# Fewer warm-up matmuls ahead of the first block, and none behind the landing of its x

**Profile.** How to read it: one execution, slowest core, us unless ns; L and a number is a source line. 1 busy time by engine, 2 the same in 40 slices (tenths; PEclk the granted TensorE clock), 3 DMA queues, 4 the chain that set the end, 5 groups by cost and what they waited for, 6 DMA issues and landing times.

```text
span 112.4 us, 1343 instructions; the slowest of 8 cores (111.1 to 112.4 us)
## 1 busy us (share of the span) xinstructions
PE 105.5 (94%) x484; PEld 87.0 (77%) x484; DVE 53.7 (48%) x69; ACT 39.5 (35%) x37; POOL 9.3 (8%) x8
## 2 busy tenths in 40 slices
PE   4999999999999999999999999999999999999910
PEld 3678888888888888888888888888888888888900
DVE  0239766419670778086836170808000222267961
ACT  4323356066605680636542425150000222212350
POOL 0000000000000009993000000000000000000000
PEclk9999999999999999999999999999999999999995
DMA  1999999999999999999999300000000000000225
GB/s 31 217 269 303 327 337 306 341 356 312 345 335 292 284 391 300 289 332 353 338 332 338 122 0 0 6 0 0 0 0 0 0 0 0 0 6 0 93 93 187
DMA packets 5382, 20.33 MB, mean 181 GB/s; under 512 B 512, under 2 KB 640, under 8 KB 3840
## 3 DMA queue, kind: packets, MB, share of 16 engines
q1 hardware_dynamic: 5376, 20.25, 56.2%
HBM read 19.20 MB, written 1.05 MB: 180 GB/s over the span
## 4 chain that ended last, share of the span: by engine, by line
PE 94%; DVE 2%; issue 1%; DVEq 0%
PE agg L383 23%; PE agg L382 23%; PE agg L381 23%; PE acc L395 5%; PE agg L405 3%; PE agg L408 3%; PE agg L411 3%; PE acc L382 3%; PE acc L383 3%; PE acc L381 3%; PE acc L398 1%; DVE normal L372 0%; DVE std L330 0%; DVE zeros L261 0%; DVE rstd L335 0%
## 5 line engine op out<-in xcount | busy, mean ns | idle before, releaser
L277 DVE TENSOR_TENSOR lo<-raw,hi 128x2048 fp32r<-128x2048 f32 (+1 forms) x16 | 32.6, 2037 | 29.7 <-ACT hi L227 29.7
L381 PE MATMUL agg<-hi 128*128 128x512 f32 x112 | 43.6, 389 | 0.0
L383 PE MATMUL agg<-hi,lo 128*128 128x512 f32 x112 | 43.6, 389 | 0.0
L382 PE MATMUL agg<-lo,hi 128*128 128x512 f32 x112 | 43.6, 389 | 0.0
L227 ACT ACTIVATE hi<-raw 128x2048 fp32r<-128x2048 f32 (+1 forms) x16 | 27.3, 1704 | 35.1 <-DMA raw<-operands 20.6
L382 PEld LDWEIGHTS agg<-lo,hi 128*128 128x128 f32 x112 | 21.0, 188 | 4.4
L381 PEld LDWEIGHTS agg<-hi 128*128 128x128 f32 x112 | 21.0, 188 | 4.3
L383 PEld LDWEIGHTS agg<-hi,lo 128*128 128x128 f32 x112 | 21.0, 188 | 4.3
L209 POOL TENSOR_TENSOR residual<-residual,bias_all 128x512 f32<-128x512 f32 x4 | 9.1, 2316 | 41.6 <-DMA residual<-x_rows 41.6
L289 DVE TENSOR_TENSOR agg_lo<-agg,agg_hi 128x512 fp32r<-128x512 f32 x4 | 2.8, 692 | 16.1 <-ACT agg_hi L242 16.1
L242 ACT ACTIVATE agg_hi<-agg 128x512 fp32r<-128x512 f32 x4 | 2.4, 597 | 18.1 <-PE agg L383 18.1
(11 more groups left out here) (45 smaller groups left out, 52.9 us busy)
## 6 DMA issues: line engine op xcount, KB each, us to landing
raw<-operands SPq DMA_DIRECT2D x12, 1024.0 KB, 19.2
raw<-operands SPq DMA_DIRECT2D x8, 256.0 KB, 5.8
raw<-operands SPq DMA_DIRECT2D x4, 512.0 KB, 9.9
w_raw<-weight SPq DMA_DIRECT2D x1, 1024.0 KB, 21.3
residual<-x_rows SPq DMA_DIRECT2D x1, 1024.0 KB, 23.1
out<-normal SPq DMA_DIRECT2D x4, 256.0 KB, 2.0
bias_all<-bias SPq DMA_DIRECT2D x1, 256.0 KB, 20.7
eye_raw<-identity SPq DMA_DIRECT2D x1, 64.0 KB, 20.6
```

The source lines that it names most:

```text
L277: nc.vector.tensor_tensor(lo[:, part], raw[:, source], hi[:, part].bitcast(FP32), ALU.subtract).then_inc(lo_ready, 1)
L381: nc.tensor.matmul(target, left_hi, right_hi, start=start, stop=False)
L382: nc.tensor.matmul(target, left_hi, right_lo, start=False, stop=False)
L383: return nc.tensor.matmul(target, left_lo, right_hi, start=False, stop=stop)
```

**Old kernel.**

| what | value |
|---|---|
| median of 3 runs | 113.78 us |
| the profiled execution | 113.92 us, span 112.4 us (111.1 to 112.4 on the 8 cores) |
| busy TensorE, VectorE, ScalarE (core 2) | 105.5, 53.7, 39.5 us |
| chain that ended last | PE 94% |
| waits of TensorE, core 2, up to 60 us | 1.6 us, for the zeros |

**Computes.**

```python
support = jnp.matmul(x, weight)        # x 4096x512, weight 512x512
output = jnp.matmul(adj, support)      # adj 4096x4096
y = x + (output + bias)
return (y - mean(y)) / sqrt(var(y) + 1e-5)   # over the 512 features, float32
```

**Change tried.** The first group of warm-up matmuls has 17 instead of 28. The wait for x of block 0 and the 10 matmuls behind it are gone.

```diff
@@ -46,8 +46,7 @@
 WEIGHT_AFTER = 12
 RESIDUAL_AFTER = 15
 WARM_COLUMNS = 256
-WARM_UP = 28
-WARM_AFTER_X = 10
+WARM_UP = 17
 PAIR = FEATURES + ROWS
@@ -393,9 +392,6 @@
             pe.wait_ge(zeros_ready, 1)
             for _ in range(WARM_UP):
                 nc.tensor.matmul(acc[:, 0, 0:WARM_COLUMNS], zeros[:, 0:P], zeros[:], start=True, stop=True)
-            pe.wait_ge(opening_x_landed[0], DMA)
-            for _ in range(WARM_AFTER_X):
-                nc.tensor.matmul(acc[:, 0, 0:WARM_COLUMNS], zeros[:, 0:P], zeros[:], start=True, stop=True)
```

**After the run.** Faster: a run takes 1.1% less time than it did.

The kernel takes 112.70 us (median of 4 runs, 112.35 to 112.80) instead of 113.84 (4 runs, 113.47 to 113.93). The ratio is 0.9888, with a 95% interval of 0.9868 to 0.9908, so it is 1.1 us faster. The profiled execution took 112.80 us.

The account below looks back on a forecast made before the run. TensorE's queue was taken as the bound. Block 0 starting 3.2 us earlier, less 1.1 for half speed and with block 1 awaiting adj, left the slowest core 1.7 us: 112.1 us, range 111.6 to 113.4.

Parts of the forecast that it names:

- The queue sets the end, until data are missing: On all cores: TensorE's queue binds, each span about 103.9 us more than its first real matmul's start; starting earlier shortens it.
- Block 0 starts at 5.3 us on the core that was slowest: Head of core 2: seventeen warm-ups end at about 5.3 us, adj is copied by 5.21, so block 0 starts there, not 8.53.
- Half speed in block 0 gives back 1.1 us: In block 0: 2.2 us of real work runs at 1.2 GHz, giving back 1.1 of the 3.2 us; it ends near 9.1.
- Block 1 can't start before its adj is there: Start of block 1: adj copied at 8.63 us on core 2, 9.53 on core 6; gains about 2.2 and 1.8 us.
- Nothing gives the gain back: Behind block 1's start: transfers are well ahead of TensorE, so no gain is lost; the slowest core should gain 1.7 us.
- The clock holds through the idle time: Between blocks 0 and 1: a core already fast idles about 1 us, and its granted clock was expected to hold.
- The way to slower that the prediction named: Gaps at 5.3 and 9 us delay one core's clock rise beyond 12 us, ending near 114.3 us; slower given 0.07.

**Why the prediction was right, and where its sizes were off.**

Forecast were 112.1 us and a gain of 1.7; measured are 112.70 and 1.1, inside the range.

**The main cause.** The kernel got faster because real matmuls stood in TensorE's queue behind 38 warm-ups whose operands had been ready for 2.0 to 3.3 us (hi of adj of block 0 copied by 4.9 to 6.0, first real matmul at 7.23 to 8.53). The gain ends where block 1 has to wait for its adj tile. On seven of eight cores block 1 now starts 0.14 or 0.15 us behind the end of that tile's copy, up to 9.90 us; on the slowest core before it started at 11.37. That the tile holds the changed kernel, and did not hold the old one, was shown by making it ready 1.0 us later with extra copies on VectorE: the changed kernel went from 112.8 to 115.12 us, the kernel before stayed at 113.93 against 113.91. That the cuts don't add up was shown by doing each alone: without the second group but with 28 warm-ups 112.87 us, with 17 and the second group 112.58, both parts 112.82, all against 113.90 on the same chip. With only one of them most cores were still held by the queue, but so near the cap that the other brought nothing more. And the cap is not that one tile: with block 0 multiplied again in place of block 1 the kernel took 112.47 us, not clearly less than 112.82, and the slowest core of its profile waited for the adj of block 2 (copied by 12.54) instead.

**The queue sets the end, until data are missing.** Right. Each core's span followed the start of its first real matmul before (103.9 to 104.1 us between them). After, it follows the start of block 1 (101.1 to 101.4 us).

**Block 0 starts at 5.3 us on the core that was slowest.** Right: 5.41 on core 2, 5.04 to 5.90 on all. Where it starts latest (cores 0, 4 and 6, 5.78 to 5.90), it waits for the hi copy of its own adj.

**Half speed in block 0 gives back 1.1 us.** The size was right where it happened, but the core that sets the end had hardly any of it. On core 3 block 0 took 3.96 us (5.04 to 9.00) instead of 2.84. But only cores 0, 1 and 3 had a clearly slow start, and on all but core 3 it was hidden in the wait for block 1. The slowest core ran nearly all of block 0 at full speed and then idled 1.69 us. A kernel with 28 warm-ups and no second group, which avoids most of the slow matmuls but starts block 0 later, was not faster (112.87).

**Block 1 can't start before its adj is there.** The right mechanism, and the largest of the terms that were mis-sized. The forecast took the landings of one execution, the latest copied by 9.53, let core 6 gain about 1.8 us by them (11.39 less about 9.6), and put the slowest core at 1.7. In the changed kernel's profile the latest was 9.75 on another core (block 1 at 9.90), in a further one 9.43, in the kernel with 17 warm-ups and the second group 9.89. When eight cores wait for a landing, the kernel pays the latest of eight in each execution, and one execution's latest is a poor estimate of it. The slowest core's span in the ten executions of the changed kernel runs from 110.7 to 111.5 us. The old kernel was hardly touched by this: its two slowest cores both needed 6.08 us for the first 28 warm-ups, and started block 0 at 8.53, whatever had landed.

**Nothing gives the gain back.** Right for the bulk: 87.3 us from block 4 to the last matmul in both. Two small terms were left out: the first block behind an idle time lasts 0.12 us longer (2.84 against 2.72), and behind the last VectorE operation the core after took 0.25 us more for its store. The first came back on every core that waited; the second goes with stores that landed in 2.2 to 2.4 us instead of 2.0 to 2.1, and wasn't isolated. With the landing these make up the difference: block 1 on the slowest core started 1.47 us earlier, not 1.8, and less 0.12 and 0.25 that is the 1.1 measured.

**The clock holds through the idle time.** It held: no core of the changed kernel's two profiles shows a fall, with idle times up to 1.69 us. But the argument for it, that the granted clock stays up through the thin slices at the end of the span, was not safe. With the adj of block 1 made ready 1.0 us later the clock fell on two cores, after idle times of 2.09 and 1.82 us, and cost 1.6 us on each. The way to slower that the prediction named was that the gaps put off the first rise to 2.4 GHz until after 12 us; no run shows that. But a near relation of it, a fall behind the second gap when the clock had already risen, is real, and these idle times were only 0.1 to 0.4 us longer than the longest of the changed kernel. That the clock held was therefore partly luck: nothing in the prediction showed how much idle time it bears ahead of a block. The Trainium skill, TensorE: Matmul & The Clock Gate, Part 1, says that "the default state is throttled, and activity releases the throttle"; the trace agrees, as the granted clock fell from 1.00 to 0.50 behind idle time, 1.2 us after the matmuls had set in again, and came back to 1.00 while TensorE was busy without a break.

**What to carry to other kernels.**

Dummy work at the head of an in-order queue is free only until the first real operand is ready; from there on it is paid one for one, until the next operand becomes the limit, and then cutting more of it brings nothing. Before adding up what two cuts bring, look for the arrival that caps both, and take the latest of all cores over several executions, not of one. Filling a wait isn't worthless either: an operand that came 1.0 us later cost the kernel before, with its longer queue, nothing, where the shorter one paid for it twice, once as idle time and once as a lower clock.

**What the runs showed of the hardware.**

- TensorE's granted clock fell from 1.00 to 0.50 after an idle time of 1.82 and 2.09 us, and not after 2.40 us on another core of the same run. The fall came 1.2 to 1.4 us after the matmuls had set in again (10.69 and 10.60; the clock fell at about 11.9), so the matmuls that ran slowly were not those next to the gap. On these two cores, and not on the three that kept the clock behind 1.86 to 2.40 us, TensorE had also idled 0.31 and 0.46 us ahead of block 0 and run all of block 0 at full speed; which of this matters was not isolated.
- In the changed kernel the records of the granted clock read 1.00 from the start of the span, while the first matmuls ran at half pace: four of 512 columns in 2.05 us on core 3, against 1.07 later. The pace shows the first rise, the record doesn't.
- The adj tile of block 1, 256 KB, issued at 2.44 us behind three others, took 6.80 us to land on core 5 of the changed kernel, and its copy ended between 8.05 and 9.89 us on the cores of the profiles in which nothing delayed it, with the same issue order. On core 5 of the run in which block 1's tile was copied by 8.05, block 2's came at 12.54, the latest of that run; in the changed kernel the two came at 9.75 and 11.29, the second held up by VectorE's work on block 1 and not by its landing (its copy began at 10.87, as the lo parts of block 1 were done).
